# The high halves of the expert weights, written by GpSimd in place of ScalarE

**Profile.** One profiled execution on the slowest core, in us unless ns is written; L12 is line 12 of the kernel. 1 busy time (PEld: TensorE's weight loads), 2 busy tenths in 40 slices (PEclk: granted clock), 3 DMA queues, 4 the chain that ended last, 5 costly groups with the idle time before them and its releaser, 6 DMA issues.

```text
span 1332.7 us, 29504 instructions
## 1 busy us (share of the span) xinstructions
PE 1119.4 (84%) x10194; PEld 783.9 (59%) x10195; DVE 759.2 (57%) x1542; ACT 566.8 (43%) x968; POOL 377.3 (28%) x343
## 2 busy tenths in 40 slices
PE   5278989999998885676204999999999999999997
PEld 4044433544543332222103888888888888888886
DVE  6345577678876772443431555555555545477776
ACT  0144867688676762665002333333333333333332
POOL 1404144014415364224022222222222220143332
PEclk9588998999999887788556999999999999999999
DMA  6011003433339329546794111111111111243333
GB/s 215 0 48 48 32 33 112 133 122 100 124 112 61 101 65 81 108 62 108 273 207 143 49 47 47 47 47 47 49 50 48 51 46 33 81 131 120 120 118 88
DMA packets 79671, 116.89 MB, mean 88 GB/s; under 512 B 16016, under 2 KB 49040, under 8 KB 79472
## 3 DMA queue, kind: packets, MB, share of 16 engines
q1 hardware_dynamic: 70688, 97.12, 29.3%
q0 software_dynamic: 8912, 18.79, 5.3%
HBM read 76.13 MB, written 39.75 MB: 87 GB/s over the span
## 4 chain that ended last, share of the span: by engine, by line
PE 62%; DVE 11%; DMA 10%; POOL 9%; issue 3%; ACT 3%; SPq 1%; another core or an unknown queue 0%; DVEq 0%; ACTq 0%; POOLq 0%
PE ps L1504 21%; PE ps L1489 21%; POOL wts L754 8%; PE ps L1422 5%; DMA wl_d<-split 5%; PE ps L1408 3%; PE ps L1329 3%; PE ps L1468 2%; DMA stage<-L_ffn_Wfc 2%; PE ps L1404 2%; DMA slot_d<-tok_id,scat_idx 2%; ACT wts L881 1%; PE ps L1341 1%; PE ps L1346 1%; PE ps L1431 1%
## 5 line engine op out<-in xcount | busy, mean ns | idle before, releaser
L902 ACT ACTIVATE work<-ps,bfc_t 128x256 f32<-128x256 f32 x440 | 184.4, 470 | 407.4 <-PE ps L1489 407.3
L881 ACT ACTIVATE wts<-ps 128x1024 f32<-128x1024 f32 (+3 forms) x384 | 292.9, 817 | 71.6 <-PE ps L1408 64.1
L1489 PE MATMUL ps<-work,wts 128*128 128x256 f16 x2640 | 299.7, 274 | 1.8 <-DVE work L1235 1.8
L1504 PE MATMUL ps<-wts,work 128*128 (+1 forms) x2640 | 297.0, 273 | 0.0
L1489 PEld LDWEIGHTS ps<-work,wts 128*128 (+1 forms) x2640 | 259.1, 98 | 33.7 <-issue 2.0
L1504 PEld LDWEIGHTS ps<-wts,work 128*128 128x128 f16 x2640 | 255.6, 98 | 29.2
L1422 PE MATMUL ps<-wts 128*32 128x512 f32 (+3 forms) x1536 | 173.7, 526 | 6.4 <-ACT wts L881 6.4
L1235 DVE COPY work<-ps 128x1024 f16<-128x1024 f16 x55 | 37.9, 691 | 229.4 <-PE ps L1468 190.2
L1246 DVE TENSOR_TENSOR work<-work 128x512 f16<-128x512 f32 x220 | 153.9, 699 | 7.5
L1408 PE MATMUL ps<-wts 64*128 64x512 f16 (+3 forms) x768 | 127.1, 346 | 24.4 <-ACT wts L881 23.7
L790 POOL DMA_INDIRECT work<-fs_d,idxc x78 | 94.4, 1210 | 44.8 <-POOL idxc L786 32.5
(11 more groups left out here) (147 smaller groups left out, 963.6 us busy)
## 6 DMA issues: line engine op xcount, KB each, us to landing
wl_d<-split SPq DMA_DIRECT2D x64, 256.0 KB
wts<-wl_d SPq DMA_DIRECT2D x32, 512.0 KB, 11.3
ys_d<-stage SPq DMA_DIRECT2D x39, 256.0 KB, 2.0
wts<-x SPq DMA_DIRECT2D x16, 512.0 KB, 3.7
stage<-L_ffn_Wfc SPq DMA_DIRECT2D x16, 512.0 KB, 4.1
stage<-L_ffn_Wproj SPq DMA_DIRECT2D x16, 512.0 KB, 4.8
fs_d<-wts SPq DMA_DIRECT2D x8, 512.0 KB, 4.0
h_d<-work SPq DMA_DIRECT2D x8, 512.0 KB, 5.0
```

Source lines behind the costliest of these rows:

```text
L881: act.activation(pbuf[:, u % 4, :, 0:w], ps[:, 2 * (u % 2):2 * (u % 2) + 2, 0:w], ACT.Exp, scale=HD ** -0.5).then_inc(e_done, 1)
L902: ins = act.activation(G32[:, j, :], ps[:, v, a * TS:(a + 1) * TS], ACT.Gelu_apprx_tanh, bias=bfc_t[:, bass.ds(e * FJ + j, 1)], scale=1.0 ...
L1489: ins = pe.matmul(ps[:, v, a * TS:(a + 1) * TS], wts[:, bass.ds(w0 + (wpart * PART + o), P)], XT[:, s, 2 * xpart + c, :], start=n == 0, st ...
L1504: ins = pe.matmul(ps[:, 4 + s, h * D:(h + 1) * D], g[:, s, j, h * P:(h + 1) * P], wts[:, bass.ds(w0 + (2 + wpart) * PART + j * D, D)], sta ...
```

**Old kernel.**

| what | us |
|---|---|
| median of 3 runs | 1334.13 (1330.95 to 1339.38) |
| the profiled execution, its own time | 1334.54 |
| its span | 1332.7 |
| TensorE matmul busy | 1119.4 (84%) |
| VectorE busy | 759.2 (57%) |
| ScalarE busy | 566.8 (43%) |
| GpSimd busy | 377.3 (28%) |

**Task.**

```python
h = jnp.einsum('bhid,oi,od->bho', x, weighted_sum, weight)      # mixes x into 512 tokens
h = jnp.concatenate([h, txt], axis=1)                           # 4 x 1024 x 256
h = h + attention(layernorm(h))        # 16 heads of 16, 4 kv heads, rotary, causal, ternary weights
xf = layernorm(h)
probs = softmax(xf @ Wr); topk_p, topk_i = top_k(probs, 2)      # gates, normalised
shared = gelu(xf @ Wfc_s + bfc_s) @ Wproj_s + bproj_s
routed = sum over e of gate[:, e] * (gelu(xf @ Wfc[e] + bfc[e]) @ Wproj[e] + bproj[e])   # 8 experts
out = h + shared + routed
```

**Change tried.** The branch `w_split` moves from the list of ScalarE to the list of GpSimd, with the same waits and the same semaphore. The scaling `act.mul` becomes a `tensor_scalar` of GpSimd with two multiplications, by 256 and by 1. The list itself isn't touched, so the high half stands at the same place among the tasks. VectorE's part, the loads and the stores stay as they are.

```diff
 @block.gpsimd ... beside(todo):
+                elif name == "w_split":
+                    e, q = CHUNKS[k]
+                    pool.wait_ge(w_in[k % 2], 16 * (k // 2 + 1))
+                    if place(e) < EARLY:
+                        pool.tensor_scalar(split_dst(e, q, 0), stage[:, k % 2, :], WS, 1.0, ALU.mult, ALU.mult).then_inc(w_hi, 1)
+                    else:
+                        if STORES[k] >= 2:
+                            pool.wait_ge(w_out[k % 2], 32 * (STORES[k] // 2))
+                        pool.tensor_scalar(split[:, k % 2, 0, :], stage[:, k % 2, :], WS, 1.0,
+                                           ALU.mult, ALU.mult).then_inc(w_hi, 1)
 @block.scalar ... beside(todo):
-                elif name == "w_split":
-                    e, q = CHUNKS[k]
-                    act.wait_ge(w_in[k % 2], 16 * (k // 2 + 1))
-                    if place(e) < EARLY:
-                        act.mul(split_dst(e, q, 0), stage[:, k % 2, :], WS).then_inc(w_hi, 1)
-                    else:
-                        if STORES[k] >= 2:
-                            act.wait_ge(w_out[k % 2], 32 * (STORES[k] // 2))
-                        act.mul(split[:, k % 2, 0, :], stage[:, k % 2, :], WS).then_inc(w_hi, 1)
```

**Forecast.** In the attention stage TensorE was taken as nearly full until about 490 us, with the split's DMAs, some 86 us, on the chain behind it. Forecast: 1334 - 17 (waits) - 5 (ScalarE's splits) = 1312 us, between 1283 and 1340.

**Effect.** The edit cost 4.6% of the run time.

| | before | after |
|---|---|---|
| median, us | 1334.2 (1330.95 to 1339.38) | 1395.72 (1393.88 to 1400.97) |
| profiled execution, span, us | 1332.7 | 1393.4 |
| ScalarE busy, us | 566.8 | 536.4 |
| GpSimd busy, us | 377.3 | 414.6 |
| VectorE busy, us | 759.2 | 769.8 |

The ratio is 1.0464, with a 95% interval of 1.0420 to 1.0508: 61 us slower.

What follows compares the result with a forecast made beforehand.

Steps and rivals of the forecast that it cites:

- as GpSimd reaches most splits ahead of VectorE, little of it shows: Attention stage: a high half on GpSimd takes an estimated 1 to 3 us, but VectorE hardly waits for it.
- GpSimd's idle share: Attention stage: beside 8 powers of 13.25 us and the scatters, GpSimd is idle for more than half of it.
- counter-case: At six splits VectorE waits about 8 us for GpSimd's scatters: 48 us against 22 saved, about 1360 us; slower by over 1%: 0.17.
- A third of ScalarE's 51.5 us of waits for DMAs: Before its high halves ScalarE idled 39.0 and 12.5 us; exponentials and scores running on would bring back 17 us.
- 5 us of its own splits: Of the 34 us of splits taken from ScalarE, only some 5 us lay on the chain and would be saved.
- The size of a high half on GpSimd: Estimated at 1 to 3 us, from an elementwise operation of 128x80 that takes GpSimd 0.43 us.
- VectorE stayed coupled: VectorE must follow each high half with the low one, and TensorE needs VectorE whenever a group of steps ends.

**Why the prediction was wrong.**

Forecast was a gain of 22 us, 1312 us; measured was a loss of 61 us, 1395.72 us.

- **The main cause: the order of GpSimd's list.** GpSimd does its list in order, and at five places a high half stood directly behind the 13.1 us power of the query and key norm. VectorE, which had worked on in the shadow of that power, now had to wait for the power's end before its low half: 8.12, 6.01, 14.70, 12.50 and 13.29 us, where the kernel before had 1.24 us in one of the five places. The 17.0 us that it had waited for the results of these powers fell away, so some 36 us net. With those five halves alone on GpSimd and all the others on ScalarE the kernel took 1379.51 us against 1338.57, 41 us slower. The rest of the 61: the last twelve of the 36 halves, which stand among the scatters, cost 12 us alone (1350.55 us against 1338.57), and two more halves, one behind a scatter and one behind a small power, 11 us together (1347.51 us with them and fifteen others on GpSimd, 1336.17 with the fifteen alone). The three sum to 64 us, each uncertain by some 5 us.
- **The step that failed: "as GpSimd reaches most splits ahead of VectorE, little of it shows".** It put the waits of VectorE for GpSimd's halves at almost nothing, and argued it from GpSimd's idle share, which is more than half of this stage. The share says nothing of a place in the list: the eight powers take 106 us, and seven of the 36 halves stood behind one whose result VectorE didn't need yet. Five of these cost 41 us. The prediction named the powers as busy time only, and never asked what VectorE was doing while they ran.
- **The way of ending slower was the wrong one, and its size was too large.** The prediction's counter-case, VectorE waiting for GpSimd to issue scatters, 8 us at each of six places, gave about 1360 us. Halves behind scatters have a price, but the last twelve, which stand among most of the scatters, cost 12 us, and not 48. The trace of the kernel before already had VectorE waiting there for DMAs; in the same places it waits for GpSimd instead, and with these twelve alone on GpSimd it began the last low half no later (631.66 us against 636.03). What the trace shows as added is at the end: the last store was given out directly behind a scatter, and landed after 15.09 us; in the kernel before the loads that wait for it began 4.8 us after its issue.
- **The gain that was forecast didn't come.** A third of ScalarE's 51.5 us of waits for DMAs was to come back, 17 us, as the exponentials could run on, and 5 us of its own splits. The waits moved to GpSimd (55.3 us), and VectorE waits behind GpSimd. The DMA pieces on the chain were 97 us after and 86 before. With the last twelve halves alone on GpSimd, where those waits lie, the kernel was 12 us slower; with fifteen others on GpSimd, which took 16 us of work from ScalarE, it took the same time, a ratio of 1.0022 (0.9989 to 1.0055). With its list free of the halves ScalarE waited for TensorE instead: it sat idle 144.2 us before the exponentials, 128.5 of that for the scores, where it had been 71.6. What the relief would be worth without a price on GpSimd isn't shown.
- **What held.** The size of a high half on GpSimd, estimated at 1 to 3 us, was 1.04 us, and VectorE stayed coupled to it as said. The Trainium skill (GPSIMD Engine Reference, Engine selection) puts one-input operations there at roughly line rate. The trace is in line with that: 1.04 us for 1024 elements of a row, against ScalarE's 1.06.

That seven halves, and not five, stand behind such powers came out later: with all halves on GpSimd and the five put ahead of their powers the kernel still took 1372.62 us, as VectorE then met the next chunk behind the same power at two of them, and waited 5.29 and 4.09 us.

What stays open is part of the 12 us of the last twelve halves. Their ten executions spread from 1341.36 to 1359.22 us, and the traced one is the shortest, so no trace shows where the longer ones lost their time. That the scatter delays the last store is read from traces; no run moved that store or that half alone.

**What to carry to other kernels.**

When an operation moves to another engine, ask what stands in front of it in that engine's order, at each of its places, and what the engine that waits for it used to do in that time; an idle share answers neither. Here 15 of the halves moved without a measurable price, and 5 behind a 13 us instruction cost 41 us. And work taken from an engine that waits for others may give nothing back, as here: look at what ends its idle time before counting the relief.

**What the runs showed of the hardware.**

A low half of VectorE, which reads two tiles, took 1.98 to 2.05 us instead of 1.23 when a second high half of GpSimd ran at its start: in one such place GpSimd's two halves ended at 280.07 us, and the low half, begun at 279.10, about 1.1 us behind them. A product of VectorE of 128x64, also with two inputs, shows it more plainly. It took 0.22 us alone, and 0.99 to 1.06 us in the five of eight places where GpSimd began a half just ahead of it. One of them, from the kernel with the fifteen halves on GpSimd (timeline):

```profile
316.62 1.04 POOL L751 TENSOR_SCALAR split<-stage 128x1024 f16<-128x1024 f32 x1
...
316.68 1.06 DVE L1065 TENSOR_TENSOR wts<-wts 128x64 f32<-128x64 f32 x1 [2.97 <-POOL wts L770]
```

The Trainium skill (SBUF — State Buffer, SBUF: two separate sides) says that VectorE operations with two SBUF inputs and GpSimd operations that read SBUF exclude each other for the whole instruction. The trace agrees for the halves. It doesn't for the power: beside its 13.14 us VectorE's rotary products of 128x640, with two inputs from SBUF, took 0.82 us each, and 0.81 to 0.83 us in the kernel after, where they ran with GpSimd idle. So the power doesn't hold VectorE off throughout.

With those fifteen halves on GpSimd VectorE's busy time was 768.2 us against 759.2. Of the 9 us, 4.1 are these small products and 0.7 the low halves. The kernel took the same time.
